# Splitting queries and keys into three parts: remainder from PSUM on VectorE, second part on ScalarE

**Profiler page.** One profiled execution on the slowest core, in us unless ns is written; L12 is line 12 of the kernel. 1 busy time (PEld: TensorE's weight loads), 2 busy tenths in 40 slices (PEclk: granted clock), 3 DMA queues, 4 the chain that ended last, 5 costly groups with the idle time before them and its releaser, 6 DMA issues. The chain is left out here.

```text
span 3295.4 us, 54715 instructions
## 1 busy us (share of the span) xinstructions
PE 3068.0 (93%) x18342; PEld 2526.6 (77%) x18342; DVE 2254.4 (68%) x4905; ACT 1304.4 (40%) x1844; POOL 832.4 (25%) x822
## 2 busy tenths in 40 slices
PE   3998897999999999997799999999999999997996
PEld 2777775787787787776488888888888888886885
DVE  5776656877677677769766666666666666663785
ACT  1444333332232232226344444444444444442664
POOL 0111110000000000003034444444444444444344
PEclk6999998999999999998799999999999999998998
DMA  3001004423233232335200000000000000001110
GB/s 123 20 20 39 26 7 143 139 91 94 86 96 92 86 97 91 97 108 169 84 21 19 19 15 19 19 19 18 15 19 19 19 18 16 20 11 58 34 51 26
DMA packets 144698, 178.03 MB, mean 54 GB/s; under 512 B 33050, under 2 KB 87198, under 8 KB 144552
## 3 DMA queue, kind: packets, MB, share of 16 engines
q1 hardware_dynamic: 143832, 175.77, 17.9%
q10 hardware_dynamic: 720, 0.40, 0.0%
HBM read 145.54 MB, written 30.54 MB: 53 GB/s over the span
## 5 line engine op out<-in xcount | busy, mean ns | idle before, releaser
L2064 PEld LDWEIGHTS at_out<-ai_values,at_prob 128*128 128x128 f32 x8192 | 998.5, 191 | 75.2 <-issue 2.6
L2064 PE MATMUL at_out<-ai_values,at_prob 128*128 (+1 forms) x8192 | 1013.1, 275 | 0.0
L2130 DVE TENSOR_REDUCE at_half_max<-at_max 128x1 f32<-128x512 f32 x1024 | 658.8, 685 | 393.0 <-PE at_max L2029 387.3
L2108 ACT ACTIVATE at_prob<-at_score 128x1024 f32<-128x1024 f32 x512 | 524.1, 1024 | 702.6 <-PE at_score L2039 700.7
L1187 ACT ACTIVATE moe_hidden<-moe_hidden,moe_b 128x512 f32<-128x512 f32 x320 | 220.2, 690 | 646.5 <-PE moe_hidden L128 556.5
L2029 PE MATMUL at_max<-ai_k_stacks,ai_q_stacks 96*128 96x512 bf16 x1024 | 326.1, 388 | 21.2 <-DVE at_half_max L2130 11.4
L2039 PE MATMUL at_score<-ai_q_stacks,ai_k_stacks 120*128 120x512 bf16 x1024 | 307.4, 381 | 0.4 <-ACT at_prob L2108 0.4
L1996 POOL TENSOR_TENSOR at_product<-at_mixed,at_weight 128x1024 f32<-128x1024 f32 x64 | 123.1, 1924 | 712.9 <-DVE at_weight L2186 712.9
L1399 DVE TENSOR_TENSOR moe_hidden<-moe_hidden,moe_spread 128x512 f32<-128x512 f32 x256 | 176.6, 690 | 137.4 <-ACT moe_hidden L1187 126.5
L126 PE MATMUL moe_hidden<-moe_x_t_hi,moe_w_hi 128*128 128x512 f32 x640 | 256.6, 401 | 10.9 <-ACT moe_hidden L1187 6.4
L126 PE MATMUL moe_y<-moe_scaled_hi,moe_w_hi 128*128 128x512 f32 x640 | 254.5, 398 | 4.6 <-DVE moe_scaled_lo L1405 4.6
(11 more groups left out here) (393 smaller groups left out, 5008.0 us busy)
## 6 DMA issues: line engine op xcount, KB each, us to landing
moe_spread<-expert_weights_dram SPq DMA_DIRECT2D x512, 128.0 KB, 2.9
parts_dram<-pj_parts SPq DMA_DIRECT2D x16, 768.0 KB, 3.5
ai_q_stacks<-parts_dram SPq DMA_DIRECT2D x384, 32.0 KB, 1.7
ai_k_stacks<-parts_dram SPq DMA_DIRECT2D x384, 32.0 KB, 1.7
pi_x<-x_ga_dram SPq DMA_DIRECT2D x16, 512.0 KB, 4.0
pi_staging<-in_moe_w_dram SPq DMA_DIRECT2D x16, 512.0 KB, 4.1
ga_x_ln<-in_x_dram SPq DMA_DIRECT2D x4, 1024.0 KB, 5.9
ga_x_res<-in_x_dram SPq DMA_DIRECT2D x4, 1024.0 KB, 5.8
```

The costliest lines, as they stand in the source:

```text
L2064: mm = pe.matmul(bank[:, place:place + V_USED], prob[head.half][:, j, t * P:(t + 1) * P], values[:, b * TILES + j, 0:V_USED], start=(j == ...
L2108: act.activation(prob[scoring.half][:, t], score_ps[t % 2][:], ACT.Exp).then_inc(prob_ready, 1)
L2130: vec.tensor_reduce(half_max[:, t, half:half + 1], max_ps[half][:], X_AXIS, ALU.max).then_inc(max_read, 1)
```

**Timings so far.**

| what | value |
|---|---|
| time, median of 3 runs | 3297.41 us (3297.09 to 3299.95) |
| time of the profiled execution | 3297.32 us |
| span of the profiled execution | 3295.4 us |
| TensorE (PE) busy | 3068.0 us, 93% |
| VectorE (DVE) busy | 2254.4 us, 68% |
| ScalarE (ACT) busy | 1304.4 us, 40% |
| GpSimd (POOL) busy | 832.4 us, 25% |
| projection stage | from about 1479 to 1582 us of the span |

**Computes.**

```python
xn = _ln(x, g1, b1)
q = _lin(xn, Wq, bq).reshape(b, n, H, HD) / np.sqrt(HD)     # HD = 16, H = 16
k = _lin(xn, Wk, bk).reshape(b, n, H, HD)
score = jax.nn.softmax(jnp.einsum('bihd,bjhd->bhij', q, k), axis=-1)
v = _lin(xn, Wv, bv).reshape(b, n, R, HD)                   # R = 8
```

**Modification.** The factor 1/sqrt(16) moves from the activation into the query weights, scaled by GpSimd at the end of the experts' stage. ScalarE writes only the first part. VectorE forms the remainder from the PSUM bank, the bias and the first part in one operation (`rest`); ScalarE casts it to the second part (`second_part`), and VectorE subtracts that for the third (`third_part`), both one step behind the first part. TensorE now waits for `rest_ready` before it reuses a bank of "Q". The fold and the last norms stand at other steps, and GpSimd forms the rows of batch 2 before its first power.

```diff
--- before.py
+++ after.py
@@ -1064,6 +1064,8 @@
                     for t in range(TILES):
                         pool.tensor_scalar(project.rows[:, t], project.rows[:, t], project.stat[:, t, 1:2],
                                            project.stat[:, t, 0:1], ALU.mult, ALU.add)
+                    pool.wait_ge(ahead_w, 16 * 3)
+                    pool.tensor_scalar(project.weights[:, 0], project.weights[:, 0], float(HEAD_DIM) ** -0.5, None, ALU.mult)
                 chunks(pool, first, main, project_rows)
 
             @block.tensor
@@ -1592,6 +1594,7 @@
         rows_ready, full = sem("rows_ready"), sem("full")
         xt_ready, x_t_ready = sem("xt_ready"), sem("x_t_ready")
         part_ready, parts_ready = sem("part_ready"), sem("parts_ready")
+        rest_ready, second_ready = sem("rest_ready"), sem("second_ready")
         parts_stored, parts_d = attention.parts_stored, attention.parts_d
         values_ready = sem("values_ready")
         vec_step = sem("vec_step")
@@ -1604,6 +1607,9 @@
 
             if count > 0:
                 engine.wait_ge(semaphore, count)
+
+        def part_bias(which, m):
+            return cols[:, 3, m:m + 1] if which else q_bias[:, m:m + 1]
 
         def bank(kind, b, n):
             return banks[number[kind, b, n] % BANKS]
@@ -1637,7 +1643,7 @@
                         sp.wait_ge(parts_ready, b * QK_USES + CHUNKS * (n + 1))
                         sp.dma_start(parts_d[which, b, :, m * P:(m + 1) * P, :].rearrange("s p n -> p s n"),
                                      parts[b % 2][:, which, m]).then_inc(parts_stored[b % 2], 16)
-                    if b == 1:
+                    if b == 2:
                         sp.wait_ge(h7_ready, 1)
                         sp.dma_start(rows_of(h_d)[LAST, :, CT:TILES], h7[:]).then_inc(h7_stored, 16)
                 sp.wait_ge(h7_stored, 16)
@@ -1667,8 +1673,8 @@
                     pool.tensor_tensor(rstd[:], var[:], power[:], ALU.pow).then_inc(rstd_ready, 1)
 
                 rows_of_batch(1)
+                rows_of_batch(2)
                 rsqrt(1)
-                rows_of_batch(2)
                 rsqrt(2)
                 rows_of_batch(3)
                 attention.prepare(pool)
@@ -1684,7 +1690,7 @@
                     if kind == "T":
                         pe.wait_ge(xt_ready, b * T_USES + n + 1)
                     elif kind == "Q":
-                        pe.wait_ge(part_ready, b * QK_USES + n + 1)
+                        pe.wait_ge(rest_ready, b * QK_USES + n + 1)
                     else:
                         pe.wait_ge(values_ready, b * TILES + n + 1)
 
@@ -1735,26 +1741,31 @@
                                              bias=cols[:, 1, k:k + 1], scale=cols[:, 0, k:k + 1])
                     ins.then_inc(xt_ready, 1)
 
-                def biased(b, n):
+                def first_part(b, n):
                     which, m, c = n // (KT * CHUNKS), n // CHUNKS % KT, n % CHUNKS
                     if n == 0:
                         past(act, parts_stored[b % 2], 16 * 2 * KT * (b // 2))
                     wait_full(act, "Q", b, n)
-                    past(act, parts_ready, b * QK_USES + n - TMPS + 1)
-                    bias = cols[:, 3, m:m + 1] if which else q_bias[:, m:m + 1]
-                    for out in (qk_tmp[:, n % TMPS], parts[b % 2][:, which, m, 0, c * CHUNK:(c + 1) * CHUNK]):
-                        ins = act.activation(out, bank("Q", b, n)[:], ACT.Identity, bias=bias,
-                                             scale=1.0 if which else float(HEAD_DIM) ** -0.5)
-                    ins.then_inc(part_ready, 1)
+                    act.activation(parts[b % 2][:, which, m, 0, c * CHUNK:(c + 1) * CHUNK], bank("Q", b, n)[:],
+                                   ACT.Identity, bias=part_bias(which, m)).then_inc(part_ready, 1)
+
+                def second_part(b, n):
+                    which, m, c = n // (KT * CHUNKS), n // CHUNKS % KT, n % CHUNKS
+                    act.wait_ge(rest_ready, b * QK_USES + n + 1)
+                    act.activation(parts[b % 2][:, which, m, 1, c * CHUNK:(c + 1) * CHUNK], qk_tmp[:, n % TMPS],
+                                   ACT.Copy).then_inc(second_ready, 1)
 
                 for u in range(T_USES):
                     turned(0, u)
                 act.wait_ge(fold_step, 4)
                 for b in range(BATCH):
                     for n in range(QK_USES):
-                        biased(b, n)
+                        first_part(b, n)
                         if b < LAST and 0 <= n - T_AT < T_USES:
                             turned(b + 1, n - T_AT)
+                        if b or n:
+                            second_part(*divmod(b * QK_USES + n - 1, QK_USES))
+                second_part(LAST, QK_USES - 1)
 
             @block.vector
             def _(vec):
@@ -1815,33 +1826,40 @@
                     vec.tensor_tensor(values[:, b * TILES + t], bank("V", b, t)[:, 0:V_WIDTH], v_bias[:],
                                       ALU.add).then_inc(values_ready, 1)
 
-                def split(b, n):
+                def rest(b, n):
                     which, m, c = n // (KT * CHUNKS), n // CHUNKS % KT, n % CHUNKS
-                    tmp = qk_tmp[:, n % TMPS]
-                    out = [parts[b % 2][:, which, m, s, c * CHUNK:(c + 1) * CHUNK] for s in range(SPLITS)]
                     vec.wait_ge(part_ready, b * QK_USES + n + 1)
-                    vec.tensor_tensor(tmp, tmp, out[0], ALU.subtract).then_inc(vec_step, step.one())
-                    step.wait()
-                    vec.tensor_copy(out[1], tmp).then_inc(vec_step, step.one())
-                    step.wait()
-                    vec.tensor_tensor(out[2], tmp, out[1], ALU.subtract).then_inc(parts_ready, 1)
+                    past(vec, parts_ready, b * QK_USES + n - TMPS + 1)
+                    vec.scalar_tensor_tensor(qk_tmp[:, n % TMPS], bank("Q", b, n)[:], part_bias(which, m),
+                                             parts[b % 2][:, which, m, 0, c * CHUNK:(c + 1) * CHUNK],
+                                             ALU.add, ALU.subtract).then_inc(rest_ready, 1)
+
+                def third_part(b, n):
+                    which, m, c = n // (KT * CHUNKS), n // CHUNKS % KT, n % CHUNKS
+                    place = slice(c * CHUNK, (c + 1) * CHUNK)
+                    vec.wait_ge(second_ready, b * QK_USES + n + 1)
+                    vec.tensor_tensor(parts[b % 2][:, which, m, 2, place], qk_tmp[:, n % TMPS],
+                                      parts[b % 2][:, which, m, 1, place], ALU.subtract).then_inc(parts_ready, 1)
 
                 query_scale(vec)
                 loading.vector(vec)
                 for u in range(T_USES):
                     turned(0, u)
-                between = {(0, 1): last_statistics, (0, 4): last_normal, (0, 6): lambda: fold(vec),
-                           (1, 1): lambda: last_modulate(SCALE_A, ALU.mult), (1, 3): lambda: last_modulate(SHIFT_A, ALU.add),
-                           (1, 5): last_statistics_h, (2, 0): last_finish}
+                between = {(0, 3): lambda: fold(vec), (1, 0): last_statistics, (1, 2): last_normal,
+                           (1, 4): lambda: last_modulate(SCALE_A, ALU.mult), (1, 6): lambda: last_modulate(SHIFT_A, ALU.add),
+                           (1, 7): last_statistics_h, (2, 1): last_finish}
                 for b in range(BATCH):
                     for n in range(QK_USES):
-                        split(b, n)
+                        rest(b, n)
                         if b:
                             value(b - 1, n)
                         if b < LAST and 0 <= n - T_AT < T_USES:
                             turned(b + 1, n - T_AT)
+                        if b or n:
+                            third_part(*divmod(b * QK_USES + n - 1, QK_USES))
                         if (b, n) in between:
                             between[b, n]()
+                third_part(LAST, QK_USES - 1)
                 for t in range(TILES):
                     value(LAST, t)
```

**Effect.** The edit hardly moved the run time (-0.47%).

The changed kernel took 3282.72 us (median of 5 runs, 3279.32 to 3284.59) against 3297.41 us before (5 runs, 3296.43 to 3299.95): a ratio of 0.9953, 95% interval 0.9939 to 0.9968, so 14.7 us less. The forecast was 3286.4 us. The profiled execution took 3284.59 us with a span of 3282.8 us; it was the slowest of the five, so the two profiles differ by 12.6 us where the medians differ by 14.7.

A forecast was written before the change was run, and what follows sets the result against it. VectorE was taken to bound the projection's batches 0 and 1, TensorE the last stretch. Saving 9.1 us on 16 splits plus about 2 us of gaps gave 11 us: 3297.4 - 11 = 3286.4 us, range 3281 to 3293.

The forecast's parts named there:

- VectorE sets the pace in batches 0 and 1: Projection stage: VectorE, busy 27.1 of 28 and 22.5 of 25 us, sets the end; only these batches' 16 splits count, 9.1 us.
- 0.57 us saved per split: VectorE's query and key splits: three steps of 1.79 us together become two of 0.61 us, 1.22 us in all.
- The price was taken from one undisturbed split: Old split's cost on VectorE, read from one split's start times: 0.72, 0.46 and 0.61, together 1.79 us.
- About 2 us back from VectorE's gaps, with the fold earlier: Batches 0 and 1: VectorE's gaps of 0.9 and 2.5 us come partly from TensorE starting late and slow behind the fold.
- Nothing from batches 2 and 3, since TensorE has no room: Last two batches of the projection: TensorE, busy 19.7 of 20 us in the last stretch, is the bound; no gain counted.
- ScalarE's sum stays, and GpSimd's scaling falls in a wait: ScalarE gets one cast for one copy, GpSimd's added scaling costs no time; neither changes the forecast time.
- The way to the other side: Remainders' VectorE-ScalarE round trip holds both engines 0.5 us more at each of 32 steps: about 3302 us; slower 0.04.

**Why the prediction held, and which of its terms missed.**

The kernel became 14.7 us faster, 3297.4 to 3282.7 us, where 11 us were forecast; the range of 3281 to 3293 us holds the result. In the profiles the projection stage fell from 102.8 to 89.2 us, by 13.6 us. "The places" below are the steps at which VectorE folds the value weights and computes the last norms, with the store and GpSimd's order that go with them. A batch begins where VectorE begins its first split operation.

**VectorE sets the pace in batches 0 and 1: right, and the main cause.** The gain comes from vector work that the query and key splits of these batches no longer need: batches 0 and 1 went from 53.4 to 42.0 us, 11.4 of the stage's 13.6 us, and VectorE's busy time in them from 50.0 to 40.1 us. With the new split alone, everything else in its old place, the stage fell by 11.5 us; with the new places alone it fell by 3.2 us. The kernels also make a chain: the new places took the stage from 102.8 to 99.6 us, the remainder from PSUM, with the third part moved one step behind, then took it to 96.6, and the cast on ScalarE to 89.2. So the cast alone is worth 7.4 of the 13.6 us. It is 14.8 us of work for VectorE over four batches, of which the half in batches 0 and 1 counts: 7.1 of the 7.4 us lie there.

**0.57 us saved per split: slightly too much.** The prediction added the starts of one old split, 1.79 us, and priced the new one at twice 0.61 us. It took the remainder from PSUM to cost what a like operation of the tail stage costs, 685 ns. In the changed kernel it takes about 748 ns, in lines of the source views (ns, min/median/max):

```profile
L1833 DVE SCALAR_TENSOR_TENSOR pj_qk_tmp<-pj_bank,pj_q_bias,pj_parts x16: 734/750/752, 1489.4 to 1555.6; 128x512 f32<-128x512 f32 x16
L1833 DVE SCALAR_TENSOR_TENSOR pj_qk_tmp<-pj_bank,pi_cols,pj_parts x16: 737/745/751, 1502.1 to 1563.9; 128x512 f32<-128x512 f32 x16
```

The like operation was the wrong one of two. The tail of the kernel before had another with the same operands, PSUM, a column as per-partition scalar, and an SBUF tensor:

```profile
L2675 DVE SCALAR_TENSOR_TENSOR tl_b_t_lo<-tl_bank,tw_cols,tl_b_t_hi x16: 736/741/752, 3038.3 to 3221.3; 128x512 fp32r<-128x512 f32 x16
```

The row that was used has the constant 0.0 there. The two rows also differ in their arithmetic: a maximum with 0.0 before the subtraction in the row that was used, a product in this one, a sum in the new remainder. No run changes the scalar alone, so that it is the column that costs the 60 ns is likely and not shown. In the changed kernel's timeline the two operations start 0.66 and 0.60 us apart, 1.26 us together, so each split saves 0.53 us: 8.5 us for sixteen instead of 9.1.

**The price was taken from one undisturbed split: this hid a gain.** Beside GpSimd, VectorE's operations of the old split were stretched. Timelines of GpSimd and of VectorE in the kernel before, in batch 2, where it is plainest:

```profile
1545.67 3.56 POOL L1662 TENSOR_SCALAR pj_rows<-pj_h,pj_moments 128x256 f32<-128x256 f32 x4 [3.11 <-DVE pj_moments L1804]
1550.02 4.13 POOL L1480 MEMSET ai_k_stacks<- 32x1024 bf16 x4
```

```profile
1546.20 0.68 DVE L1825 CAST pj_parts<-pj_qk_tmp 128x512 bf16<-128x512 f32 x1
1546.91 0.93 DVE L1827 TENSOR_TENSOR pj_parts<-pj_qk_tmp,pj_parts 128x512 bf16<-128x512 f32 x1
1548.84 0.82 DVE L1825 CAST pj_parts<-pj_qk_tmp 128x512 bf16<-128x512 f32 x1
1551.24 1.02 DVE L1825 CAST pj_parts<-pj_qk_tmp 128x512 bf16<-128x512 f32 x1
1552.29 0.69 DVE L1827 TENSOR_TENSOR pj_parts<-pj_qk_tmp,pj_parts 128x512 bf16<-128x512 f32 x1
```

The median cast takes 0.43 us and the median third part 0.69. Over the operations of batches 0 and 1 that recur, the time above each one's median adds up to 2.1 us before and 0.2 us after; with the new split in the old places it is 0.1 us, with the old split in the new places 1.3. GpSimd gained as well. The group of its row normalisations, and VectorE's third parts, before and after:

```profile
L1662 POOL TENSOR_SCALAR pj_rows<-pj_h,pj_stat 128x256 f32<-128x256 f32 x20 | 18.3, 928 | 7.1 <-DMA pj_stat<-h_stat_dram 7.1
L1827 DVE TENSOR_TENSOR pj_parts<-pj_qk_tmp,pj_parts 128x512 bf16<-128x512 f32 x32 | 23.6, 736 | 1.1
```

```profile
L1668 POOL TENSOR_SCALAR pj_rows<-pj_h,pj_stat 128x256 f32<-128x256 f32 x20 | 12.8, 652 | 11.4 <-DMA pj_stat<-h_stat_dram 11.4
L1841 DVE TENSOR_TENSOR pj_parts<-pj_qk_tmp,pj_parts 128x512 bf16<-128x512 f32 x32 | 22.1, 695 | 0.0
```

GpSimd's mean is 902 ns with the old split in the new places and 706 ns with the new split in the old places, so it is mainly the split and not the order that it feels. The Trainium skill, "SBUF — State Buffer", section "Who interferes with whom", says that a VectorE instruction with two SBUF inputs contends with a GpSimd instruction that reads SBUF and not with one that only writes it, that a copy or cast in a mode that uses both port pairs contends with GpSimd, and that one with at most one SBUF input outside those modes does not contend. The trace agrees: none of the 32 remainders, whose two tensors lie one in PSUM and one in SBUF, took over 752 ns, while third parts, with both in SBUF, reach 934 ns in the changed kernel. Beside GpSimd's writing memsets a third part of the kernel before took 0.69 us, its median, and a cast 1.02.

**About 2 us back from VectorE's gaps, with the fold earlier: right in kind, and rather more than 2 us.** The mechanism is in the traces. In the kernel before TensorE waited 9.74 us for the folded value weights, and VectorE, busy meanwhile, then waited 1.87 us in batch 1 for a first part, for whose product ScalarE had itself waited 12.66 us on TensorE. TensorE started late and slow, as forecast: in the 5.2 us after its wait (1515.4 to 1520.6) its granted clock was 0.50 of full speed, the 1.2 GHz level. With the new split in the old places TensorE's wait is as long, 9.76 us, and VectorE, now quicker, waits 3.47 us in batch 1. With the new places it has no wait over 0.1 us there, with either split. From the start of the stage to the end of batch 1 (us, each from one profile):

| | old places | new places |
|---|---|---|
| old split | 62.7 | 59.5 |
| new split | 54.2 | 50.7 |

The places are worth 3.2 us with the old split and 3.5 with the new one, the split 8.5 and 8.8. For the whole stage the places are worth 3.2 us with the old split but only 2.1 with the new one, because batch 2 gives 1.4 back. The fold was not moved without the norms, so what each of the two moves brings is not shown. In part it was luck that batches 0 and 1 gave 11.4 us where 11 were forecast: a split saved less than was thought, and the stretched operations and the places gave more.

**Nothing from batches 2 and 3, since TensorE has no room: the step that failed.** They gained 1.7 us together (40.1 to 38.4): batch 2 fell from 21.3 to 18.4 us, and batch 3 rose from 18.8 to 20.0. Putting the old split back in them alone lengthened the stage by 2.4 us. The claim was read from the stretch of batch 3, where TensorE is busy for 19.7 of 20 us, and carried over to batch 2. There, before, TensorE was busy for only 18.50 of 21.29 us, and VectorE for 20.57 without a wait over 0.1 us, so VectorE set the pace in this batch too:

```profile
1542.27:1563.56 21.29, 18.50 (x111) 15.66 (x110) 20.57 (x44) 14.85 (x25) 10.16 (x16) 1.00 0.48 174
```

A part of the gain went into a new wait. In the changed kernel TensorE's waits from 1500 us on are these (us in total, times, longest), and GpSimd's timeline shows what the second waits for:

```profile
PE pj_bank L126 <- DVE pj_x_t_lo L1821: 3.2, 1, 3.2
PE pj_bank L1701 <- POOL pj_rows L1668: 2.6, 1, 2.6
```

```profile
1531.53 1.01 POOL L1673 TENSOR_TENSOR pj_rstd<-pj_var,pj_power 128x4 f32<-128x4 f32 x1 [18.00 <-DVE pj_var L1781]
1532.53 2.85 POOL L1668 TENSOR_SCALAR pj_rows<-pj_h,pj_stat 128x256 f32<-128x256 f32 x4
```

The first ended at 1503.55, in batch 0. The second lasted until 1535.53 and was for the first four row tiles of batch 3. In GpSimd's list these stand behind its second power, and that one waits for the last norm's variances, which VectorE now makes after the last split step of batch 1 and not two steps earlier. All four kernels with the new places have this wait (2.6 to 3.5 us), and neither of the two with the old places has it: with the new split in the old places batches 2 and 3 took 37.1 us, 1.4 less than in the changed kernel.

**ScalarE's sum stays, and GpSimd's scaling falls in a wait: right.** ScalarE is busy for 54.4 us in the four batches before and 53.9 after. The scaling took 1.9 us at 1422.1, and the trace shows no engine waiting for it.

**The entry** was 0.6 us shorter and was not in the sum. It varies from 7.7 to 9.3 us over the six profiles, so nothing is read into it.

**The way to the other side**, a round trip between VectorE and ScalarE that costs 0.5 us at each step, did not come about: VectorE's idle time for ScalarE's first parts is 5.5 us in all of the changed kernel's stage, 3.5 of it in batch 3, where TensorE sets the pace.

**What to carry to other kernels.**

Ask separately for each stretch which engine has no idle time, and count an operation taken off it only there; batch 3 said nothing about batch 2. A long wait of another engine (here 9.7 us of TensorE) costs nothing while the engine that sets the pace is busy through it, but look at what that engine waits for afterwards: here 1.9 us, and 3.5 us once it had become quicker. Price a new operation by a row with the same operands and arithmetic, down to whether its scalar is a constant or a column, and price a removed one by its mean and not by its undisturbed case.

**What the runs showed of the hardware.**

- A scalar_tensor_tensor of VectorE on 128x512 fp32, one tensor in PSUM and one in SBUF, took 685 ns (median of 32) with a constant scalar and 741 to 750 ns (medians of three groups of 16) with a per-partition column. The first takes a maximum and the others a product or a sum, so the scalar is not the only difference.
- A VectorE operation of 0.68 us had its successor start 0.72 us after its own start where that one needed its result (1507.70 and 1508.42 in the kernel before), and 0.60 us after where it did not (1508.32 and 1508.92 in the changed kernel).
- A cast of 128x512 from fp32 to bf16 on VectorE, 0.43 us undisturbed, took up to 1.02 us while GpSimd was writing or normalising; GpSimd's 128x256 normalisations took 928 ns in the mean beside the old split and, in the same places, 706 ns beside the new one.
